# Joining a cross-attention layer and the feed-forward layer behind it into one program

**Profiler page.** The page is one execution under the profiler, slowest core; times in us unless marked ns, Lnnn a source line. Parts: engine busy times, 40 slices in busy tenths (PEclk is TensorE's granted clock), DMA queues, the critical chain, the costliest instruction groups (busy, mean ns, idle before and its releaser), DMA issues. The chain is left out here.

```text
span 2114.4 us, 33308 instructions
## 1 busy us (share of the span) xinstructions
PE 2014.8 (95%) x12656; PEld 1654.4 (78%) x12656; DVE 1280.8 (61%) x2270; ACT 795.6 (38%) x2370; POOL 517.4 (24%) x545
## 2 busy tenths in 40 slices
PE   6999999999999989999999999998389999999998
PEld 5888888888888878888877777776267788888887
DVE  5555555655555554334254677775457877877787
ACT  5555555755555532111122454544132221222211
POOL 3222222312133225111021333331110222222321
PEclk9999999999999999999999999999599999999999
DMA  6100000200011113201042000000312355554545
GB/s 226 47 5 7 5 5 13 80 25 30 29 60 55 36 40 105 64 27 50 10 132 70 12 23 15 22 23 16 121 41 70 116 188 197 179 171 154 181 155 190
DMA packets 78569, 158.37 MB, mean 75 GB/s; under 512 B 8848, under 2 KB 31120, under 8 KB 78480
## 3 DMA queue, kind: packets, MB, share of 16 engines
q0 software_dynamic: 23712, 87.04, 12.4%
q1 hardware_dynamic: 54768, 70.17, 10.0%
HBM read 140.41 MB, written 16.78 MB: 74 GB/s over the span
## 5 line engine op out<-in xcount | busy, mean ns | idle before, releaser
L48 PE MATMUL four_banks<-xT_all,m_w_hi 128*128 128x512 f32 x1024 | 321.5, 395 | 1.1 <-PEq L1905 1.1
L48 PEld LDWEIGHTS four_banks<-xT_all,m_w_hi 128*128 128x128 f32 x1024 | 192.7, 188 | 46.9 <-issue 1.2
L2252 POOL DMA_INDIRECT ring<-in_table,x_row x128 | 124.1, 969 | 427.5 <-DVE y_all L2355 297.8
L48 PE MATMUL four_banks<-xT_all,m_w_lo 128*128 128x512 f32 x512 | 202.3, 395 | 0.0
L511 ACT ACTIVATE prob<-four_banks,mx,rms 128x128 f32<-128x128 f32 x256 | 114.0, 463 | 92.4 <-DVE mx L645 92.4
L1120 DVE TENSOR_SCALAR f_relu<-bank,f_b 128x512 f32<-128x512 f32 x64 | 47.9, 749 | 163.8 <-ACT f_h_hi L1063 163.8
L1063 ACT ACTIVATE f_h_hi<-bank,f_b 128x512 fp32r<-128x512 f32 x64 | 44.1, 689 | 257.6 <-PE bank L48 257.6
L289 POOL TENSOR_TENSOR rms<-ssq,constants 128x8 f32<-128x8 f32 x64 | 13.0, 204 | 437.7 <-ACT junk L496 264.4
L1787 DVE TENSOR_REDUCE l_roped<-four_banks 128x16 f32<-128x2048 f32 x32 | 73.4, 2293 | 69.7 <-PE four_banks L1474 69.4
L48 PEld LDWEIGHTS four_banks<-xT_all,m_w_lo 128*128 128x128 f32 x512 | 96.1, 188 | 23.1
L48 PE MATMUL four_banks<-wo_hi,oT_hi 128*128 128x512 f32 x256 | 106.4, 415 | 4.7 <-DVE oT_lo L660 4.7
(11 more groups left out here) (290 smaller groups left out, 5303.2 us busy)
## 6 DMA issues: line engine op xcount, KB each, us to landing
f_stage<-in_w POOLq DMA_DIRECT2D x14, 512.0 KB, 4.5
f_x_in<-x SPq DMA_DIRECT2D x18, 256.0 KB, 2.8
ctx_in<-in_ctxT SPq DMA_DIRECT2D x32, 128.0 KB, 2.5
x_in<-in_x SPq DMA_DIRECT2D x16, 256.0 KB, 2.6
x<-xres SPq DMA_DIRECT2D x16, 256.0 KB, 2.0
x<-l_res SPq DMA_DIRECT2D x16, 256.0 KB, 2.1
m_stage<-in_gate SPq DMA_DIRECT2D x8, 512.0 KB, 6.3
m_stage<-in_up SPq DMA_DIRECT2D x8, 512.0 KB, 7.3
```

Source lines behind the costliest of these rows:

```text
L48: mm = pe.matmul(out, st, mv, start=first and n == 0, stop=last and n == len(terms) - 1)
L2252: pool.indirect_dma_start(ring[:, slot, :], None, table, bass.IndirectOffsetOnAxis(ap=row[:, tile_of(g), k:k + 1], axis=0)).then_inc(S[f"g ...
```

**Old kernel.**

- time, median of 3 runs: 2117.63 us (2115.39 to 2118.01)
- profiled execution: 2116.2 us
- its span in the profile: 2114.4 us
- PE busy (TensorE matmuls): 2014.8 us, 95%
- PEld busy (TensorE weight loads): 1654.4 us, 78%
- DVE busy (VectorE): 1280.8 us, 61%
- ACT busy (ScalarE): 795.6 us, 38%
- POOL busy (GpSimd): 517.4 us, 24%

**Reference program.**

```python
x = x + _L1_xattn_ref(_layernorm(x), ctx, pos, pos, Wq, Wkv, Wout, bout)
x = x + _L1_ffn_ref(_layernorm(x), W_q, keys, down_embed, up_embed, gate_w, up_w, down_w)

def _L1_ffn_ref(hidden_states, W_q, keys, down_embed, up_embed, gate_w, up_w, down_w):
    queries = (hidden_states @ W_q).reshape(2, n, RETRIEVAL // 2)
    routing = jnp.einsum('tnd,tdk->tnk', queries, keys)
    scores2, idx2 = jax.lax.top_k(routing, TOP_K)
    ...
    scores, pk = jax.lax.top_k(all_scores, TOP_K)
    de, ue = down_embed[indices], up_embed[indices]
    ew = jax.nn.silu(jnp.einsum('nh,nkh->nk', x, de)) * jax.nn.softmax(scores, axis=-1)
    experts_states = jnp.einsum('nk,nkh->nh', ew, ue)
    mlp = jax.nn.silu(x @ gate_w) * (x @ up_w) @ down_w
    return mlp + experts_states
```

**Patch.**

- The two blocks after the attention are gone; their work is in the same block as the rest, with no barrier between.
- x3 stays on the chip: the attention's bias is added by GpSimd to the input tile two steps early (`add_bias`), `add_y` adds the projection in place, and the MLP adds its output to the same tiles. x3 is still stored to memory for the experts, which load it.
- In the attention's loop each step also takes the statistics of tile s-1 (`statistics_y`, `root_y`), norms it (`layer_norm_y`), and turns and cuts tile s-2 (`turn_y`, `y_hi`, `y_lo`); this covers tiles 0 to 11. Tiles 12 to 15 are turned among and behind the last step.
- The router's products stand among the last tile's, and so do the gate and up products of the MLP's step 0 (`ahead["tensor"]`), with the first weights loaded and cut ahead.
- `find_rows` of a group moves from the second half of a step to the first half of the next; the experts' gathers start at half-step 9 instead of 8 of 64.

```diff
+    def turn_y(pe, t):
+        pe.wait_ge(*at("yn_ready", t))
+        if turned_here(t):
+            pe.wait_ge(*at("m1_in", t + 2))
...
+        turn(pe, y_bank(t), yn_of(t), "yT_turned")
...
 (tensor, step)
             if there(s + 1):
                 turn_q(pe, s + 1, 0)
+            if turned_here(s - 2):
+                turn_y(pe, s - 2)
+            if isinstance(s, int) and s == NB - 1:
+                turn_y(pe, SHORT)
             if there(s):
                 score_shifted(pe, s, 1)
+            if isinstance(s, int) and s == NB - 1:
+                turn_y(pe, SHORT + 1)
+                route_queries(pe, 0)
...
         all_steps(pe, step)
+        ahead["tensor"](pe, 0)
+        route_queries(pe, 1)
+        output(pe, NB - 1)
+        turn_y(pe, SHORT + 2)
+        ahead["tensor"](pe, 1)
+        turn_y(pe, SHORT + 3)
+        route_queries(pe, 2)
+        ahead["multiplied"](pe)
+        route_queries(pe, 3)
+        for g in range(4):
+            route(pe, g)
...
     def add_y(dve, s):
+        dve.wait_ge(*at("bo_added", s))
         dve.wait_ge(*at("y_made", s))
-        if there(s - 1):
-            dve.wait_ge(S["stored"], 16 * s)
-        dve.tensor_tensor(res[:], x_all[:].rearrange("p b d -> p (b d)")[:, bass.ds(s * DM, DM)], bank[6][:], ALU.add
-                          ).then_inc(S["y_added"], 1)
+        dve.tensor_tensor(x_of(s), x_of(s), bank[6][:], ALU.add).then_inc(S["y_added"], 1)
...
 (vector, step)
+            if isinstance(s, int) and s == NB - 1:
+                ahead["vector"](dve, 0)
...
             if there(s - 1):
                 add_y(dve, s - 1)
+                dve.wait_ge(*at("y_added", s - 1))
...
             if there(s + 4):
                 statistics(dve, s + 4)
...
+            if there(s - 1):
+                statistics_y(dve, s - 1)
+            if turned_here(s - 2):
+                y_lo(dve, s - 2)
...
+            if there(s - 1):
+                layer_norm_y(dve, s - 1)
...
             if there(s + 1):
                 maxima(dve, s + 1, 0)
...
         all_steps(dve, step)
+        ahead["vector"](dve, 1)
+        spread(dve, 1)
+        add_y(dve, NB - 1)
+        y_lo(dve, SHORT + 2)
+        statistics_y(dve, NB - 1)
+        ahead["vector"](dve, 2)
+        layer_norm_y(dve, NB - 1)
+        ahead["vector"](dve, 3)
+        y_lo(dve, SHORT + 3)
+        spread(dve, 2)
+        spread(dve, 3)
...
-def l1_ffn_front(nc, sb, sem, bank, ident, x3, wr, keys, mlp_pieces, stage, wp, xT_all, z, r, y, ln):
...
+    def tensor_ahead(pe, j):
+        gate_and_up(pe, 0, 0, 0, j)
+    def multiplied(pe):
+        pe.wait_ge(S["prod_ready"], J)
...
+    def vector_ahead(dve, i):
+        if i == 0:
+            cut_lo(dve, 0, 0)
+            cut_lo(dve, 0, 1)
+        if i == 1:
+            multiply(dve, 0, 0)
+        if i == 2:
+            cut_lo(dve, 0, 2)
+        if i == 3:
+            multiply(dve, 0, 1)
```

More of the change, by code:

```diff
@@ L1269, in all_steps @@
             step(s)
-        for s in range(UNEVEN, LAST):
+        for s in range(UNEVEN, NB):
             step(s)
@@ L1393, in step @@
                 by_cosine(pool, s + 1, 1)
+            if there(s + 2):
+                add_bias(pool, s + 2)
             if there(s + 4):
                 root(pool, s + 4)
+            if there(s - 1):
+                root_y(pool, s - 1)
             if isinstance(s, int) and s == 0:
                 cut_wo()
+            if isinstance(s, int) and s == 1:
+                cut_wr()
         root(pool, 3)
         pool.wait_ge(S["bo_loaded"], 16)
+        for t in range(2):
+            add_bias(pool, t)
         all_steps(pool, step)
+        pool.wait_ge(*at("shifted1", NB - 1))
+        for c in range(4):
+            pool.memset(z[c][:], 0.0).then_inc(S["pads_set"], 1)
+        split_o(pool, NB - 1)
+        root_y(pool, NB - 1)
     def turn(pe, b, src, what):
@@ L1524, in output, with y_bank, yT_of, route_queries @@
         project(pe, 6, oTp, KD, wop, slice(0, DM), "y_made")
+    def y_bank(t):
+        return {13: 4, 14: 7, 15: 7}.get(t, 5) if isinstance(t, int) else 5
+    def turn_y(pe, t):
+        pe.wait_ge(*at("yn_ready", t))
+        if turned_here(t):
+            pe.wait_ge(*at("m1_in", t + 2))
+        elif t == SHORT:
+            pe.wait_ge(*at("m1_in", NB - 1))
+        elif t == SHORT + 2:
+            pe.wait_ge(*at("o_ready", NB - 1))
+        elif t == SHORT + 3:
+            pe.wait_ge(*at("yT_lo", t - 1))
+        turn(pe, y_bank(t), yn_of(t), "yT_turned")
+    def yT_of(c, part, k):
+        return yT[part][:, k, c * TOKENS:(c + 1) * TOKENS] if c < 3 else yT3[part][:, k, :]
+    def route_queries(pe, c):
+        if c == 0:
+            pe.wait_ge(S["w_cut"], 4)
+            pe.wait_ge(*at("yT_lo", SHORT))
+        if c == 1:
+            pe.wait_ge(*at("yT_lo", SHORT + 1))
+        if c == 2:
+            pe.wait_ge(S["z_ready"], 2)
+        if c == 3:
+            pe.wait_ge(*at("yT_lo", NB - 1))
+        pairs = [((wrp[0][:, k, :], wrp[1][:, k, :]), (yT_of(c, 0, k), yT_of(c, 1, k))) for k in range(KD)]
+        product(pe, bank[(5, 4, 5, 1)[c]][:], pairs).then_inc(S["rq_made"], 1)
+    def route(pe, g):
+        if g == 0:
+            pe.wait_ge(S["keys_loaded"], 32)
+        pe.wait_ge(S["z_ready"], 6 if g < 2 else 8)
+        for t in range(4):
+            for i in range(2):
+                mm = pe.matmul(bank[ROUTE_BANK[g]][:, (2 * t + i) * K:(2 * t + i + 1) * K],
+                               z[2 * i + g // 2][:, 4 * (g % 2) + t].rearrange("p k e -> p (k e)"), key_sb[:, i, :], start=True, stop=True)
+        mm.then_inc(S["routed"], 1)
+    ROUTE_BANK = (6, 4, 0, 2)
     def tensor_ahead(pe, m):
@@ L1540, in tensor_ahead, with tensor @@
             turn_q(pe, 0, 0)
-    def tensor(pe):
+    def tensor(pe, ahead):
         def step(s):
@@ L1701, in scalar @@
         all_steps(act, step)
+        ahead["scalar"](act, 1)
+        o_hi(act, NB - 1)
+        ahead["scalar"](act, 2)
+        y_hi(act, SHORT + 2)
+        ahead["scalar"](act, 3)
+        y_hi(act, SHORT + 3)
+        for g in range(4):
+            keep_routes(act, g)
     chain = [0]
@@ L1801, in add_y, with yn_of, yT_tile, statistics_y @@
     def add_y(dve, s):
+        dve.wait_ge(*at("bo_added", s))
         dve.wait_ge(*at("y_made", s))
-        if there(s - 1):
-            dve.wait_ge(S["stored"], 16 * s)
-        dve.tensor_tensor(res[:], x_all[:].rearrange("p b d -> p (b d)")[:, bass.ds(s * DM, DM)], bank[6][:], ALU.add
-                          ).then_inc(S["y_added"], 1)
+        dve.tensor_tensor(x_of(s), x_of(s), bank[6][:], ALU.add).then_inc(S["y_added"], 1)
+    def yn_of(t):
+        return yn[t % 2 if isinstance(t, int) and t > SHORT else 0]
+    def yT_tile(t, part):
+        if isinstance(t, int) and t >= SHORT:
+            return yT3[part][:, :, (t - SHORT) * P:(t - SHORT + 1) * P]
+        return yT[part][:, :, bass.ds(t * P, P)]
+    def statistics_y(dve, t):
+        then(dve, dve.bn_stats(bn_y[:], x_of(t)))
+        dve.bn_aggr(mv_y[:], bn_y[:]).then_inc(S["stats_y"], 1)
+    def layer_norm_y(dve, t):
+        before = t - 2 if isinstance(t, int) and t > SHORT else t - 1
+        if there(before):
+            dve.wait_ge(*at("yT_turned", before))
+        dve.wait_ge(*at("ln_y_ready", t))
+        dve.tensor_scalar(yn_of(t)[:], x_of(t), mv_y[:, 0:1], mv_y[:, 1:2], ALU.subtract, ALU.mult).then_inc(S["yn_ready"], 1)
+        dve.tensor_copy(ln_y[:, bass.ds(t * 2, 2)], mv_y[:])
+    def y_lo(dve, t):
+        dve.wait_ge(*at("yT_hi", t))
+        dve.tensor_tensor(yT_tile(t, 1), bank[y_bank(t)].rearrange("p (k t) -> p k t", k=KD), yT_tile(t, 0), ALU.subtract
+                          ).then_inc(S["yT_lo"], 1)
+    def spread(dve, c):
+        dve.wait_ge(S["pads_set"], PADS + c + 1)
+        dve.wait_ge(S["rq_made"], c + 1)
+        for e in range(2):
+            rows = slice(K * e, K * (e + 1))
+            dve.tensor_scalar(z[c][rows, :, :, e], bank[(5, 4, 5, 1)[c]][rows, :].rearrange("p (t k) -> p t k", k=K), 1.0, None, ALU.mult
+                              ).then_inc(S["z_ready"], 1)
+    PADS = 6
     def vector_ahead(dve, layer, m):
@@ L1841, in vector_ahead, with vector @@
             by_sine(dve, 1, 0)
-    def vector(dve):
+    def vector(dve, ahead):
         def step(s):
@@ L1861, in step @@
                 statistics(dve, s + 4)
+            if isinstance(s, int) and s == NB - 1:
+                y_lo(dve, SHORT)
+            if there(s - 1):
+                statistics_y(dve, s - 1)
+            if turned_here(s - 2):
+                y_lo(dve, s - 2)
+            if isinstance(s, int) and s == NB - 1:
+                y_lo(dve, SHORT + 1)
+            if there(s - 1):
+                layer_norm_y(dve, s - 1)
+            if isinstance(s, int) and s == NB - 1:
+                spread(dve, 0)
             if there(s + 1):
@@ new lines, in l1_mlp_experts, with load_weights, first_load, sync @@
```

(231 more changed lines are left out.)

598 lines of the change are left out of this document (159 added, 439 removed).

**Estimate beforehand.** TensorE was taken to bound the attention's loop, but not the stretch around its end. 2117.6 - 79.2 - 9.8 + 26 = 2054.6 us, plus allowances of 9 and 5 us, gave 2068.6, predicted as 2069 us, range 2057 to 2085.

**After the run.** New time over old: 0.970, so faster.

The kernel after takes 2052.28 us in the median of 4 runs (2050.93 to 2054.23), beside 2116.51 us for the kernel before (4 runs, 2112.85 to 2118.01). The ratio is 0.970, with a 95% interval from 0.9683 to 0.9717: it is faster, by 64 us. The profiled execution has a span of 2052.5 us, 61.9 less than before.

What follows compares the result with a forecast made beforehand.

Steps and rivals of the forecast that it cites:

- The floor of the sum: Whole kernel: the time before, 2117.6 us, less 79.2 and 9.8 us, plus 26 us of TensorE work, giving 2054.6 us.
- 79.2 us of gap: Between the attention's last TensorE product and the MLP's start at 1565.7 us: the change takes out all 79.2 us.
- 9.8 of idle time in the last tile: Attention's last tile, 1450 to 1486.5 us: TensorE's 9.8 us of idle time can be filled with MLP products.
- 26 us of TensorE's own work: Work staying on TensorE at full clock: four router quarters 11.5 us, key products 7.25, 64 transposes an estimated 7.
- 14 of waits: Allowances on top of the 2054.6 us: 9 us for tile 15's chain and 5 us for the attention's loop.
- tile 15's chain: Last tile, projection through norm, transposes and router to keys: little TensorE work beside it, so 9 us allowed.
- 5 us were allowed for the loop: Attention's loop: added VectorE work and a GpSimd round trip cost 0.3 us a tile, 5 us in all.
- VectorE's slack: Attention's loop: about 2.5 us more VectorE work per tile fits, narrowly, into its 4.1 us wait for the scores.
- The strongest way to a slower kernel: Attention's loop: VectorE overruns its slack, delaying maxima over 3 us in each of 16 tiles; with bad tail about 2125 us.

**Why the prediction was wrong.**

**What the time is made of.** The kernel became faster mainly because the serial stage behind the attention is gone. From the last tile's softmax sum to the MLP's first output product it was 103.2 us, with TensorE busy 1.98 us in 33.5 and at 0.54 of its clock; it is 33.6 us now, with TensorE busy for 40.00 of 40 us at 1.00. That is 69.6 us less, for which the attention's loop pays 19.2 more. In both kernels TensorE runs the same products in those two stretches; it stood still for 53.5 us in them and now does for 8.7. The rest, 12.5 us, came from the MLP, where nothing was expected.

**The step that failed: the MLP was taken over at its old price.** The floor of the sum (2117.6 - 79.2 - 9.8 + 26 = 2054.6 us) changed only the gap and the last tile and left the MLP's time as it was. That term was zero, and it measured -12.5 us. In the kernel before, the MLP's gate and up products start 233.2 ns apart, in the kernel after 226.7. With 384 or 128 bytes of unused space in front of the weights in the kernel before, and no other change, they start 226.7 ns apart, the stretch from the first output product to the end falls from 537.4 to 528.5 us in both, and the kernel took 2108.2 and 2106.8 us beside 2115.0. So 9 us of the 12.5 come from where the tiles lie: a small tile of 128 bytes in front of the weights put them at a multiple of 256 bytes, 128 off the tokens, and the new layout happens to have both at the same offset. Which of the two counts, the distance or the address itself, no run separates. For the remaining 3.5 us there is a reading of the traces and no run. Compared with the two runs with unused space, the kernel after waits 4.0 us instead of 6.0 for its MLP's products. It has no stretch at the lower clock until the very end, where they have two of 3.4 us, each behind a wait of 2 to 3 us, which is an estimated 3.4 us lost in both together. Behind its last product it needs 1.6 us more (8.8 instead of 7.2).

With the MLP at its new price the sum would have read 2068.6 - 12.5 = 2056.1 us, 3.8 above the measured 2052.3. The range ended at 2057 because 2054.6 was called a floor.

**The size of the gap: right, the way it is made up: not.** 79.2 us of gap and 9.8 of idle time in the last tile were to go, 26 us of TensorE's own work and 14 of waits to stay, together 49 us less. The three stretches before the MLP's first output product gave 1.0 + 19.2 - 69.6 = -49.4 us. That the two agree so closely is luck, as the next paragraph shows.

**The 14 us of waits: wrong on both sides, and it cancelled.** 9 us were allowed for tile 15's chain of sum, norm, transposes, cuts and router. TensorE does not stand still there: with the MLP's first products moved behind the key products it waited 4.7 and 3.4 us and the kernel took 2065.7 us, 13.4 more, so those products fill the chain. 5 us were allowed for the loop. Its 19.2 us less 14 tiles of transposes at 0.45 and one router quarter of 2.9 leave 10 us, of waits and of the lower clock behind them. 7 of them are one round: GpSimd stood 11.5 us before the cut of the router's weights with the next context tile's cut behind it. With that cut moved from step 1 to step 12 the round took 21.6 us instead of 28.4, and the kernel 2045.3 us. Also, the 9.8 us of idle time in the last tile were taken off whole, and not all of it went: three waits of the last two tiles, 3.4 us together (1.9 and 0.9 us for copies by ScalarE, 0.5 for a cut by GpSimd), stand in both traces.

**VectorE's slack: right.** The 2.5 us per tile that it was to get in addition and the round trip to GpSimd went into the 4.1 us that it waited for the scores; it still waits 1.7 us a tile, and a normal round grew from 20.3 to 21.2 us. The strongest way to a slower kernel, a delay of over 3 us in each tile, did not come about.

**What the gap was.** Keeping x3 on the chip, alone in the kernel before, took 9.1 us off that stretch and 9.5 us off the time. The first MLP products in the tail are worth 11.9 us of it. The other 48.6 of the 69.6 us (69.6 - 9.1 - 11.9, if the parts simply add, which no run showed) are put down to the barrier and the statistics, norms and transposes of 16 tiles, done one behind the other and mostly at the lower clock. No run took them apart. The trace of the kernel before says where the time stood: of the 103.2 us TensorE was idle for 48.1, and 40.9 of these were waits for a normed tile. One such wait, 4.55 us, was behind a norm that took 5.95 us instead of 0.54 while GpSimd cut the MLP's first weights.

**What to carry to other kernels.**

A stage in which the bounding engine is nearly idle is worth almost its whole length when its pieces fit into another engine's waits: price it as the gap minus the bounding engine's own work at full clock, and look for the cost in the order of the in-order queues, where one early cut held a whole round for 7 us. A change that moves tiles can also change the price of instructions that it does not touch. Before "the rest stays as it is" goes into a sum, compare the start-to-start time of the main matmul with that of the same shape elsewhere in the kernel: 233 ns stood here beside 228 ns in the `down` products, in the trace of the kernel before.

**What the runs showed of the hardware.**

Where tiles lie in the on-chip memory changes the pace of a float32r product of 512 columns that has its 128x128 weights loaded beside it: 233.2 ns with the tokens 640 and the weights 768 bytes above a multiple of 1024, 226.7 ns with the weights, and all tiles behind them, moved up by 384 or 128 bytes, in 1156 to 1173 pairs each. Distance (128 bytes, against 512 and 256) and the weights' own address (a multiple of 256, against 128 above one) changed together. The same offset for both operands does not make every product fast: in the attention's loop of the kernel after, the products of the context with the key and value weights have it and start 230.8 ns apart (122 pairs), and why is open. The Trainium skill (TensorE: Matmul & The Clock Gate, "Step-by-step: what each phase is for") says that the engine reads the streamed operand and the weights through two independent ports. The pace here depends on where the tiles lie all the same, and the measurement decides; whether and how the two reads meet is not shown. The Trainium skill (TensorE: Matmul & The Clock Gate, "Back-to-back issue gap") puts an isolated gap at about 216 ns for 512 columns; the MLP's products of all these runs are 226.6 ns apart in the mean at best.

A VectorE operation beside a long GpSimd one can wait for nearly all of it. In the kernel before, the norm of one tile took 0.54 us beside nothing of the kind, and 5.95 us beside GpSimd's cut of 6.72 us, and ended within 0.3 us of it; with x3 kept on the chip it was 5.95 beside 6.71 us again:

```profile
1535.42 6.72 POOL L1922 TENSOR_TENSOR m_w_lo<-m_stage,m_w_hi 128x3072 fp32r<-128x3072 f32 x1 [36.53 <-ACT m_w_hi L1979]
1535.86 0.69 DVE L2004 TENSOR_TENSOR xT_all<-four_banks,xT_all 128x512 fp32r<-128x512 f32 x1
1536.47 5.95 DVE L1998 TENSOR_SCALAR r_xn<-y_all,y_ln 128x512 f32<-128x512 f32 x1
1542.48 2.17 PE L1932 MATMUL four_banks<-ident,r_xn 128*128 128x128 f32 x8 [4.55 <-DVE r_xn L1998]
```

The low half of a turned tile (`xT_all`), which reads one input from TensorE's output banks, ran beside the same cut in its usual 0.69 us. The Trainium skill (GPSIMD Engine Reference, "Specifications") says that the two engines share their interfaces to the on-chip memory, with contention for VectorE instructions in a two-port mode or with two inputs there; the trace agrees that they contend, with 5.95 against 0.54 us, and does not show which of the two cases the norm is. The change also removed this wait, as it takes GpSimd's long cut out of the front.

A wait of 3.23 us of TensorE in the attention's loop cost 7 us, as the engine went on at the lower of its two clocks behind it (1.2 instead of 2.4 GHz; granted clock 0.50 from 1203.6 to 1213.6 us, 0.87 in the mean over the 40 us around it). With the wait gone, the granted clock of those 40 us was 1.00.
